# A decoder layer on one core: TensorE's loop of four tiles written out

## The chip, the core and the metric

The kernel runs on one NeuronCore of a Trainium2 chip. The core has five engines, each with a program of its own: TensorE (matmuls into PSUM; PE, with PEld for its weight loads), VectorE (DVE), ScalarE (ACT), GpSimd (POOL), and SyncE (SP), which here only starts DMA transfers. They meet through semaphores: an instruction waits until a semaphore has reached a value, and adds to one when it is done. The metric is the time of one execution on the device, in microseconds.

## The reference

The input `x` has 128 sequences of 64 positions with 128 features; `ctx_1024` has the same shape. Three blocks follow one another, each on a layer norm of `x` and added to it:

```python
def _layernorm(x, axis=-1, eps=1e-05):
    m = jnp.mean(x, axis=axis, keepdims=True)
    v = jnp.var(x, axis=axis, keepdims=True)
    return (x - m) / jnp.sqrt(v + eps)

# self-attention: 16 heads of 64, rotary embedding on q and k, causal mask
x = x + _L0_attn_ref(_layernorm(x, axis=-1), L0_attn_W_qkv, L0_attn_W_out)
# cross-attention to ctx_1024: 16 heads of 8, biases on q, k, v and the output
x = x + _L0_xattn_ref(_layernorm(x, axis=-1), ctx_1024, ctx_1024, L0_xattn_Wq, L0_xattn_bq, L0_xattn_Wk, L0_xattn_bk, L0_xattn_Wv, L0_xattn_bv, L0_xattn_Wo, L0_xattn_bo)
# weights turned to +1 or -1 by sign, times scale, plus bias, clipped to +-100
x = x + _L0_ffn_ref(_layernorm(x, axis=-1), L0_ffn_weights, L0_ffn_scale, L0_ffn_bias)
return x
```

All arrays are float32. The kernel computes the query, key and value projections from a high and a low part of each operand, as three matmuls (lines 393 to 395 and 401 to 403).

## The kernel before, in words

The 8192 rows of `x` are cut into 64 tiles of 128 rows, two sequences each. A tile passes through stages 0 to 7: layer norm and transposition, projections, self-attention scores, their softmax and output, cross-attention, the feed-forward block, the store. The work is a software pipeline. A **step** takes two tiles further by a stage each; in one step TensorE works on tiles of up to six stages. In the names of the code `a2` is the even tile of a step that is at stage 2, `b2` the odd one.

The order of the work is written by hand: each engine has a function `step(s)` in which its operations stand in the order in which the engine does them, each behind waits on semaphores for its operands and for the PSUM buffer that it writes. `read_out` (line 257) finds, from tables of the order in which a PSUM buffer is filled, which earlier reader has to be done.

Steps run from -1 to 37. The function `run` (line 213) writes the first nine and the last eight out one by one, with waits on constants. Steps 8 to 29 are a loop (`Fori`, line 217) of eleven passes with two steps, thus four tiles, in each. In a loop the values to wait for grow from pass to pass, so there they are held in registers, and `Tile.looped` says that a tile's number is such a register. In looped steps a wait that another one implies is left out (`if not a2.looped`). Every engine calls `run(engine, step)`, TensorE in line 692.

The parts of TensorE's step that the text speaks of: `scores` (masks in line 410, then 32 small matmuls in line 422), `attend` (line 431, 32 small matmuls), `cross_scores` (line 446), `cross_attend` (line 456), `transposes` (line 463), `out_proj` (line 438), `projection_t` (lines 393 to 395) and `projection` (lines 401 to 403). Each step begins with `scores` of tile `a2` (line 478) and has a second run of `scores`, `attend` and `cross_scores` in its middle (line 599). On VectorE, line 1016 adds the cross-attention's output to the residual.

Of the kernel before, what the change touches and what calls it, by code (L numbers as in the profile page):

```python
# [32 lines left out]
def decoder_layer(nc, x, ctx_t, w_q, w_k, w_v_in, w_o, c_wq, c_wk, c_wv, c_wo, c_bq, c_bk, c_bv,  # L33
# [3 lines left out]
    LAST_STEP = NT // 2 - 2 + LAST_STAGE  # L37
    LOOP_FROM, LOOP_TO = (LAST_STAGE + 2) // 2 * 2, NT // 2 - 2

    with ExitStack() as ctx:  # L40
# [146 lines left out]
        class Tile:  # L187

            def __init__(self, base, off):  # L190
                self.base, self.off = base, off
                self.looped = not isinstance(base, int)
                self.n = base + off
                whole = off if self.looped else base + off
                self.par, self.upar = whole % 2, whole // 2 % 2

                self.landed = (self.n - self.par) * 8 + 16

                self.through = self.n - self.par + 2
# [5 lines left out]
        class Step:  # L205

            def __init__(self, base, off=0):
                self.base, self.off = base, off

            def tile(self, stage, half):
                return Tile(self.base, self.off + 2 * (1 - stage) + half)

        def run(eng, body, first=-1):
            for s in range(first, LOOP_FROM):
                body(Step(2 * s))
            with eng.Fori(2 * LOOP_FROM, 2 * LOOP_TO - 1, 4) as s:
                body(Step(s, 0))
                body(Step(s, 2))
            for s in range(LOOP_TO, LAST_STEP + 1):  # L220
                body(Step(2 * s))

# [34 lines left out]
        def read_out(held, me, s):  # L257

            for back in range(1, (LAST_STAGE + 1) * len(held)):
                stage, half, done = held[(me - back) % len(held)]  # L260
                tile = Tile(s.base, s.off + 2 * (1 - stage - (len(held) - 1 - me + back) // len(held)) + half)
                if tile.exists():
                    return done, tile.n + 1
            return FIRST_IN[[held is of for of in (in_slot0, in_slot1, in_slot2, in_bank0, in_bank1)].index(True)]
# [33 lines left out]
        def _(sp):  # L298
# [22 lines left out]
            def step(s):  # L321
# [51 lines left out]
                if b2.exists():  # L373
                    sp.wait_ge(d_k1sin, b2.n + 1)
                    sp.sem_inc(s_to_k1)
                    swap(k_swap[1], k_sin[1], k1_swapped)

            run(sp, step)
            for t in (Tile(NT - 2, 0), Tile(NT - 1, 0)):
                sp.wait_ge(y_stored[t.par], t.landed)  # L380

        @block.tensor
        def _(pe):
# [82 lines left out]
            def step(s):  # L466
                a0, b0, a1, b1, a2, b2 = (s.tile(*at) for at in ((0, 0), (0, 1), (1, 0), (1, 1), (2, 0), (2, 1),))
                a3, b3, a4, b4, b5 = (s.tile(*at) for at in ((3, 0), (3, 1), (4, 0), (4, 1), (5, 1),))
                if a2.exists():
                    pe.wait_ge(*read_out(in_slot0, SCORES_A, s))  # L470
                    if not a2.exists(2):
                        pe.wait_ge(act_setup, 1)
                    if not a2.looped:
                        pe.wait_ge(g_q1, a2.through)
                    pe.wait_ge(g_k1, a2.through)
                    pe.sem_inc(t_to_s)
                    masks(scores_psum_a)
                    scores(scores_psum_a, a2).then_inc(t_s, 1)
                if b3.exists():
                    pe.wait_ge(*read_out(in_slot1, ATTEND_B, s))  # L480
                    pe.wait_ge(a_pT, b3.n + 1)
                    pe.sem_inc(t_to_o)
                    attend(attend_psum_b, b3).then_inc(t_o, 1)
                if a3.exists():
                    pe.wait_ge(*read_out(in_slot2, C_SCORES_A, s))
                    pe.wait_ge(a_cq, a3.n + 1)
                    cross_scores(c_scores_psum_a, a3).then_inc(t_cs, 1)
# [196 lines left out]
                if a2.exists():  # L684
# [4 lines left out]
                    pe.wait_ge(a_x1T, a2.n + 1)  # L689
                    mm(c_q_psum_a[:, 0:P], cwq[:], x1nT[a2.par][:], start=True, stop=True).then_inc(t_cq, 1)  # L690

            run(pe, step)

        @block.scalar
        def _(act):
# [5 lines left out]
            def step(s):  # L701
# [136 lines left out]
                if b3.exists():  # L838
# [6 lines left out]
                    last.then_inc(a_ck, 1)  # L845

            run(act, step)

        @block.vector
# [350 lines left out]
```

## Time and profile before

| | us |
|---|---|
| median of 3 runs | 1034.88 |
| lowest and highest of them | 1030.81, 1037.29 |
| the profiled execution | 1040.6 |
| its span, first to last instruction | 1038.7 |
| TensorE's mean granted clock | 0.954 of 2.4 GHz |

The profile is of one execution. The views used below: the page (busy time of each engine, and the span in 40 slices), the list of who waited for whom, the instructions of one source line, the timeline, the busy time in chosen windows, and the DMA queues. Times in the trace are from the span's start. A matmul's end is modelled, and matmuls overlap, so TensorE's busy time counts the time in which at least one is under way. "issue" as a releaser means that the engine waited for nothing that the profile shows.

### The profile page before, as it was taken

What the parts mean: (1) busy time and instruction counts of PE and PEld (TensorE: products, weight loads), DVE (VectorE), ACT (ScalarE), POOL (GpSimd) and SP (SyncE); (2) the same over time, 40 slices, a digit from 0 to 9 for tenths busy, and PEclk for the clock granted to TensorE, in tenths of its full rate; (3) what the DMA queues carried; (4) which work ended last, traced back from release to release, by engine and by line L of the source; (5) the groups of instructions that cost most, each with busy time, mean ns of one, the idle gap of its engine ahead of it and who ended that gap; (6) DMA issues with size and microseconds to landing.
All of it is one profiled execution on the core that took longest, in us unless ns stands there. A gap on an engine that the chain in (4) does not pass through costs nothing.

```text
span 1038.7 us, 43962 instructions
## 1 busy us (share of the span) xinstructions
PE 934.8 (90%) x18386; PEld 824.3 (79%) x18386; DVE 853.9 (82%) x1291; ACT 652.3 (63%) x1350; POOL 809.3 (78%) x968
## 2 busy tenths in 40 slices
PE   5689999999989899798989989899898998999985
PEld 3588888889878688687878878788787887888863
DVE  3789999999869698797987869878797887999862
ACT  2257677767657476575765756656675665676773
POOL 2768898988868688687886868878787886888854
PEclk8999999999989899998998989989998998999997
DMA  4644344434333333433433424334334243344200
GB/s 120 143 109 100 84 95 104 98 86 100 85 87 88 82 81 83 92 82 79 97 80 81 98 61 104 79 76 103 69 91 97 62 99 79 85 97 99 61 15 14
DMA packets 64534, 89.57 MB, mean 86 GB/s; under 512 B 13536, under 2 KB 47456, under 8 KB 64352
## 3 DMA queue, kind: packets, MB, share of 16 engines
q1 hardware_dynamic: 64352, 86.73, 36.4%
q8 instruction: 165, 2.70, 1.1%
q14 instruction: 17, 0.14, 0.0%
HBM read 15.37 MB, written 4.19 MB: 19 GB/s over the span
## 4 chain that ended last, share of the span: by engine, by line
PE 84%; issue 7%; DVE 3%; POOL 2%; ACT 2%; SPq 1%; DMA 1%; POOLq 0%; DVEq 0%
PE slot L463 11%; PE bank L438 10%; PE slot L446 7%; PE slot L431 7%; PE slot L422 6%; PE slot L393 6%; PE slot L394 6%; PE slot L395 6%; PE slot L456 5%; PE slot L401 3%; PE slot L403 3%; PE slot L402 3%; PE slot L410 2%; PE bank L614 1%; PE bank L514 1%
## 5 line engine op out<-in xcount | busy, mean ns | idle before, releaser
L393 PE MATMUL slot<-xnT_hi,w_hi 128*128 128x256 f32 x512 | 156.5, 306 | 7.7 <-POOL xnT_lo L1145 5.1
L394 PE MATMUL slot<-xnT_lo,w_hi 128*128 128x256 f32 x512 | 145.9, 285 | 0.0
L395 PE MATMUL slot<-xnT_hi,w_lo 128*128 128x256 f32 x512 | 145.8, 285 | 0.0
L438 PEld LDWEIGHTS bank<-wo,oT 128*128 128x128 f32 x1024 | 121.8, 192 | 6.1 <-DVE x L916 0.5
L438 PE MATMUL bank<-wo,oT 128*128 128x128 f32 x1024 | 124.7, 275 | 0.3 <-DVE x L916 0.3
L1041 POOL TENSOR_TENSOR rstd<-veps,neg_half 128x1 f32<-128x1 f32 x192 | 105.5, 550 | 15.0
L393 PEld LDWEIGHTS slot<-xnT_hi,w_hi 128*128 128x128 f32 x512 | 99.0, 193 | 9.6 <-issue 6.5
L431 PE MATMUL slot<-pT,v 64*64 64x64 f32 x4096 | 86.8, 231 | 18.8 <-issue 18.0
L1101 POOL TENSOR_TENSOR cprobs<-cexps,cinv 128x1024 f32<-128x1024 f32 x32 | 60.9, 1903 | 49.6 <-DVE cinv L1008 49.3
L394 PEld LDWEIGHTS slot<-xnT_lo,w_hi 128*128 128x128 f32 x512 | 99.3, 194 | 0.0
L395 PEld LDWEIGHTS slot<-xnT_hi,w_lo 128*128 128x128 f32 x512 | 98.8, 193 | 0.0
L431 PEld LDWEIGHTS slot<-pT,v 64*64 64x64 f32 x4096 | 77.0, 146 | 23.5 <-issue 23.4
L857 DVE TENSOR_TENSOR q_sin<-slot,rope_s 128x1024 f32<-128x1024 f32 x64 | 78.0, 1219 | 18.6 <-PE slot L395 18.6
L446 PE MATMUL slot<-ck_j,cqT 32*64 32x256 f32 x1024 | 84.0, 418 | 10.2 <-issue 9.6
L801 ACT COPY oT<-slot 128x1024 f32<-128x1024 f32 x32 | 32.4, 1012 | 90.5 <-PE slot L431 90.5
L1039 POOL TENSOR_TENSOR veps<-mv,eps 128x1 f32<-128x1 f32 x192 | 36.8, 192 | 61.7 <-DVE mv L873 38.2
L422 PEld LDWEIGHTS slot<-k_cos,q_cos 64*64 64x64 f32 x4096 | 78.0, 145 | 5.8 <-issue 1.7
L1117 POOL TENSOR_TENSOR q_cos<-q_cos,q_swap 128x1024 f32<-128x1024 f32 x32 | 75.9, 2371 | 4.1 <-DMA q_swap<-q_sin 4.1
L422 PE MATMUL slot<-k_cos,q_cos 64*64 64x64 f32 x4096 | 78.0, 230 | 0.5 <-issue 0.4
L1055 POOL TENSOR_TENSOR q_cos<-q_cos,q_swap 128x1024 f32<-128x1024 f32 x32 | 76.1, 2379 | 3.0 <-DMA q_swap<-q_sin 3.0
L857 DVE TENSOR_TENSOR q_cos<-slot,rope_c 128x1024 f32<-128x1024 f32 x64 | 77.7, 1214 | 0.0
L857 DVE TENSOR_TENSOR k_cos<-slot,rope_c 128x1024 f32<-128x1024 f32 x64 | 77.7, 1213 | 0.0
(162 smaller groups left out, 2859.5 us busy)
## 6 DMA issues: line engine op xcount, KB each, us to landing
q_swap<-q_sin SPq DMA_DIRECT2D x256, 128.0 KB
k_swap<-k_sin SPq DMA_DIRECT2D x256, 128.0 KB, 2.4
x_in<-in_x SPq DMA_DIRECT2D x64, 64.0 KB, 2.0
x_res<-in_x SPq DMA_DIRECT2D x64, 64.0 KB, 2.8
ctxT<-in_ctx_t SPq DMA_DIRECT2D x64, 64.0 KB, 2.5
out_y<-y SPq DMA_DIRECT2D x64, 64.0 KB, 2.4
probs<-in_w_q SPq DMA_DIRECT2D x1, 512.0 KB, 3.6
probs<-in_w_k SPq DMA_DIRECT2D x1, 512.0 KB, 3.9
```

The costliest lines, as they stand in the source:

```text
L393: mm(cols, hi, hi_x[:], start=True, stop=False)
L394: mm(cols, hi, lo_x[:], start=False, stop=False)
L395: last = mm(cols, lo, hi_x[:], start=False, stop=True)
L422: last = mm(psum[seq(half), col:col + SEQ], q[seq(par), at:at + SEQ], k[seq(par), at:at + SEQ], start=False, stop=True, skip_group_check=True)
L431: last = mm(psum[seq(par), col:col + SEQ], v[t.par][seq(b), head * HD:(head + 1) * HD], pT[t.par][seq(b), par * (PAIRS // 2) + pair // 2, ...
L438: last = mm(psum[:, 0:D], oT[t.par][:, pair, :], wo[:, pair, :], start=pair == 0, stop=pair == PAIRS - 1)
L446: last = mm(to.rearrange("p (j b k) -> p j b k", b=NB, k=SEQ)[:, :, b, :], cqT[t.par][quad(g), seq(b)], ck_j[t.par][quad(g), :, seq(b)], s ...
L463: last = transpose(to, squares_of, ident[:])
L857: return tt(by_head(dst[:], SEQ), by_head(psum[:], SEQ), table[:].unsqueeze(1).broadcast_to([P, H, SEQ]), ALU.mult)
L1041: tt(rstd[k][t.par][:], veps[k][t.par][:], neg_half[:], ALU.pow).then_inc(g_rstd[k], 1)
L1055: tt(q_cos[1][b2.upar][:], q_cos[1][b2.upar][:], q_swap[1][:], ALU.add).then_inc(g_q1, 2)
L1117: tt(q_cos[0][b1.upar][:], q_cos[0][b1.upar][:], q_swap[0][:], ALU.add).then_inc(g_q0, 2)
```

## The change

TensorE no longer calls `run`. Its 39 steps are written out one after the other, with the tile's number a constant in each, so that its waits are on constants. Steps 8 to 29 are still marked as looped, so that the same waits are left out as before. To that end `looped` is a parameter of `Tile` and `Step` instead of being read off the number's type, and `read_out` asks the step for its tile. `run` itself stays as it is for VectorE, ScalarE, GpSimd and SyncE, whose programs are unchanged.

```diff
--- before.py
+++ after.py
@@ -187,11 +187,10 @@
         class Tile:
 
 
-            def __init__(self, base, off):
-                self.base, self.off = base, off
-                self.looped = not isinstance(base, int)
+            def __init__(self, base, off, looped=False):
+                self.base, self.off, self.looped = base, off, looped
                 self.n = base + off
-                whole = off if self.looped else base + off
+                whole = base + off if isinstance(base, int) else off
                 self.par, self.upar = whole % 2, whole // 2 % 2
 
                 self.landed = (self.n - self.par) * 8 + 16
@@ -205,18 +204,18 @@
         class Step:
 
 
-            def __init__(self, base, off=0):
-                self.base, self.off = base, off
+            def __init__(self, base, off=0, looped=False):
+                self.base, self.off, self.looped = base, off, looped
 
             def tile(self, stage, half):
-                return Tile(self.base, self.off + 2 * (1 - stage) + half)
-
-        def run(eng, body, first=-1):
-            for s in range(first, LOOP_FROM):
+                return Tile(self.base, self.off + 2 * (1 - stage) + half, self.looped)
+
+        def run(eng, body):
+            for s in range(-1, LOOP_FROM):
                 body(Step(2 * s))
             with eng.Fori(2 * LOOP_FROM, 2 * LOOP_TO - 1, 4) as s:
-                body(Step(s, 0))
-                body(Step(s, 2))
+                body(Step(s, 0, True))
+                body(Step(s, 2, True))
             for s in range(LOOP_TO, LAST_STEP + 1):
                 body(Step(2 * s))
 
@@ -258,7 +257,7 @@
 
             for back in range(1, (LAST_STAGE + 1) * len(held)):
                 stage, half, done = held[(me - back) % len(held)]
-                tile = Tile(s.base, s.off + 2 * (1 - stage - (len(held) - 1 - me + back) // len(held)) + half)
+                tile = s.tile(stage + (len(held) - 1 - me + back) // len(held), half)
                 if tile.exists():
                     return done, tile.n + 1
             return FIRST_IN[[held is of for of in (in_slot0, in_slot1, in_slot2, in_bank0, in_bank1)].index(True)]
@@ -689,7 +688,9 @@
                     pe.wait_ge(a_x1T, a2.n + 1)
                     mm(c_q_psum_a[:, 0:P], cwq[:], x1nT[a2.par][:], start=True, stop=True).then_inc(t_cq, 1)
 
-            run(pe, step)
+
+            for s in range(-1, LAST_STEP + 1):
+                step(Step(2 * s, 0, LOOP_FROM <= s < LOOP_TO))
 
         @block.scalar
         def _(act):
```

TensorE's program before, at the place where the loop's body ends (the first rows belong to step 9, 11, ... 29; the last one is what follows after the loop's exit; in brackets are the semaphores waited for):

```order
L463 MATMUL slot<-ident,probs 128x128 [waits d_q0]
L463 MATMUL slot<-ident,probs 128x128 x7
L690 MATMUL bank<-x1nT,cwq 128x128 [waits a_x1T]
L217 REGISTER_ALU
L217 COMPARE_AND_BRANCH
L410 MATMUL slot<-mask_bf,ident_bf 64x512 [waits g_k1,a_coT,g_q1]
```

The same place now, between steps 8 and 9, as it stands between all of them (lines are numbered one lower in the changed file, so line 409 is line 410 of before):

```order
L462 MATMUL slot<-ident,probs 128x128 [waits d_q0]
L462 MATMUL slot<-ident,probs 128x128 x7
L689 MATMUL bank<-x1nT,cwq 128x128 [waits a_x1T]
L409 MATMUL slot<-mask_bf,ident_bf 64x512 [waits a_coT,g_k1]
L409 MATMUL slot<-mask_bf,ident_bf 64x512 x3
L421 MATMUL slot<-k_cos_1,q_cos_1 64x64 x32
```

The counter's addition and the branch are gone; the matmuls follow one another.

TensorE's program before, at the loop's first rows, where its body begins:

```order
L217 ISA
L410 MATMUL slot<-mask_bf,ident_bf 64x512 [waits a_coT,g_k1]
L410 MATMUL slot<-mask_bf,ident_bf 64x512 x3
L422 MATMUL slot<-k_cos_1,q_cos_1 64x64 x32
L480 REGISTER_ALU
L431 MATMUL slot<-pT,v 64x64 [waits a_pT]
L431 MATMUL slot<-pT,v 64x64 x31
L485 REGISTER_ALU
L486 REGISTER_ALU [waits d_k0]
L446 MATMUL slot<-ck_j,cqT 64x4x64 [waits a_cq]
L446 MATMUL slot<-ck_j,cqT 64x4x64 x7
```

And the same rows of a looped step now:

```order
L409 MATMUL slot<-mask_bf,ident_bf 64x512 [waits a_coT,g_k1]
L409 MATMUL slot<-mask_bf,ident_bf 64x512 x3
L421 MATMUL slot<-k_cos_1,q_cos_1 64x64 x32
L430 MATMUL slot<-pT,v 64x64 [waits a_pT]
L430 MATMUL slot<-pT,v 64x64 x31
L445 MATMUL slot<-ck_j,cqT 64x4x64 [waits a_cq,d_k0]
L445 MATMUL slot<-ck_j,cqT 64x4x64 x7
```

The register operations are gone (`L217 ISA` is several of them fused in one instruction), the wait for `d_k0` that one of them carried stands at the matmul, and all else is in its old order.

## Rows read from the trace of the kernel before

**Rows 1.** The page: TensorE's busy time, and its granted clock in 40 slices.

```profile
PE 934.8 (90%) x18386; PEld 824.3 (79%) x18386; DVE 853.9 (82%) x1291; ACT 652.3 (63%) x1350; POOL 809.3 (78%) x968
...
PEclk8999999999989899998998989989998998999997
```

**Rows 2.** Waits of TensorE, 257.07 to 925.10 us: total us, times, longest.

```profile
PE slot L410 <- issue: 35.2, 10, 3.8
PE slot L431 <- issue: 13.8, 20, 1.9
PE slot L446 <- issue: 9.2, 11, 1.1
```

**Rows 3.** Instructions of line 217, whole span: duration ns least/median/most, first and last start.

```profile
L217 PEldq FUSED_REGOPS  x11: 41/41/44, 228.7 to 865.5; - x11
...
L217 DVEq COMPARE_BRANCH  x11: 50/56/67, 265.6 to 904.3; - x11
...
L217 POOLq COMPARE_BRANCH  x11: 40/45/45, 273.7 to 912.5; - x11
...
L217 PEldq COMPARE_BRANCH  x11: 83/3967/4187, 286.0 to 924.5; - x11
```

**Rows 4.** TensorE's timeline at the loop's first turn: start us, us, instruction, idle before.

```profile
286.29 0.39 PE L690 MATMUL bank<-x1nT,cwq 128*128 128x128 f32 x2
290.45 0.42 PE L410 MATMUL slot<-mask_bf,ident_bf 64*64 64x512 bf16 x4 [3.77 <-issue]
290.67 1.91 PE L422 MATMUL slot<-k_cos,q_cos 64*64 64x64 f32 x64
...
295.38 1.98 PE L446 MATMUL slot<-ck_j,cqT 32*64 32x256 f32 x16
```

**Rows 5.** Busy time in windows: single steps, the clock's dip, all 21 steps.

```profile
core 0: us, PE busy (x) PEld busy (x) DVE busy (x) ACT busy (x) POOL busy (x), PEclk, DMA share, GB/s
115.77:145.16 29.39, 27.73 (x576) 24.90 (x575) 26.58 (x41) 20.19 (x43) 25.26 (x31) 1.00 0.37 85
145.16:173.12 27.96, 27.55 (x576) 24.75 (x576) 26.49 (x41) 20.20 (x43) 25.20 (x31) 1.00 0.45 102
173.12:201.23 28.11, 27.80 (x575) 24.98 (x575) 26.48 (x41) 20.20 (x43) 25.20 (x31) 1.00 0.42 97
201.23:229.19 27.96, 27.43 (x576) 24.72 (x575) 26.39 (x41) 20.08 (x43) 25.18 (x30) 1.00 0.43 96
229.19:257.07 27.88, 27.47 (x576) 24.77 (x575) 26.40 (x41) 20.19 (x43) 25.23 (x31) 1.00 0.43 98
...
290.45:321.32 30.87, 30.12 (x576) 26.75 (x576) 24.88 (x39) 18.68 (x39) 22.81 (x24) 0.89 0.35 77
...
257.07:925.10 668.03, 609.82 (x12055) 541.15 (x12054) 554.91 (x841) 425.05 (x883) 529.68 (x631) 0.95 0.38 85
...
290.70:297.50 6.80, 6.05 (x149) 4.63 (x142) 2.48 (x3) 1.60 (x3) 1.90 (x1) 0.50 0.46 101
```

**Rows 6.** The same for line 410's instructions alone, the first column its matmuls.

```profile
257.07:925.10 668.03, 18.61 (x168) 5.15 (x168) 0.95 0.38 85
```

**Rows 7.** Waits of TensorE in the five steps, 115.77 to 257.07 us.

```profile
PE slot L431 <- issue: 2.8, 5, 1.3
PE slot L446 <- issue: 0.4, 1, 0.4
```

**Rows 8.** DMA queues, 257.07 to 925.10 us: packets, MB, share of 16 engines.

```profile
q8 instruction: 115, 1.88, 1.3%
```

**Rows 9.** DMA queues, 115.77 to 257.07 us.

```profile
q8 instruction: 23, 0.38, 1.2%
```

**Rows 10.** Waits of VectorE in the step from 229.19 to 257.07 us.

```profile
DVE x L1016 <- PE bank L514: 0.6, 1, 0.6
```

## The prediction

> **What bounds the kernel now.** I read the page first, then who TensorE waits for, then the program's own branch lines, then the work step by step. A step is TensorE's work from one `scores` of an a-tile (line 478) to the next: two tiles, 575 or 576 matmuls.
>
> The page [rows 1] shows TensorE as the busiest engine, 90% of the span, and its granted clock dipping again and again from the twelfth slice on. So TensorE is short of being full, and something slows its clock at intervals.
>
> The waits say what the other 10% is. In the stretch from 257.07 to 925.10 us TensorE waits for no other engine at all; each of its three groups of idle time ends on "issue", time in which it waited for nothing that the profile shows [rows 2]: 35.2 us before the mask matmuls of line 410, ten times, and 13.8 and 9.2 us inside `attend` and `cross_scores`.
>
> Line 217 is the loop itself [rows 3]. TensorE's compare-and-branch takes 3967 ns in the median and 83 ns at the least, the ones of VectorE and GpSimd 56 and 45 ns. The loop makes eleven passes, so its branch is taken ten times and falls through once. The timeline at the first turn [rows 4] shows the consequence: after the step's last matmuls (line 690, from 286.29) nothing for 3.77 us, then the scores group in 1.91 us and `cross_scores` in 1.98 us.
>
> That slowness is the clock. Windows over single steps [rows 5]: the granted clock is 1.00 (2.4 GHz) in the five steps from 115.77 to 257.07, and 0.50 (1.2 GHz) from 290.70 to 297.50, right behind the turn. The step from 290.45 keeps TensorE busy 30.12 us for 576 matmuls; the five steps at full clock keep it busy 27.43 to 27.80 us for the same. What the engine did before the clock fell is the idle 3.77 us; the shorter idle times of the five steps, 1.3 us at the longest [rows 7], left the clock at 1.00.
>
> **The change, part by part.** The waits name the same semaphores at the same matmuls, now against constants; the matmuls stand in the same order; the other four engines' programs are the same row for row. What goes is the loop's control on TensorE.
>
> How long the changed stretch takes now: 257.07 to 925.10 is 668.03 us. It holds 168 mask matmuls [rows 6], eight to a step, so 21 steps of 31.81 us. It is TensorE busy 609.82 us [rows 5] plus idle 35.2 + 13.8 + 9.2 = 58.2 us [rows 2]; the two make the whole.
>
> How long such steps take without a taken branch: the five steps from 115.77 to 257.07 [rows 5] take 29.39, 27.96, 28.11, 27.96 and 27.88 us, mean 28.26; TensorE is busy 27.60 us of that in the mean, and the other 0.66 is the idle of [rows 7], 2.8 + 0.4 us over five steps. The last of the five is already the loop's first half pass.
>
> 1. The taken branches: ten times, 35.2 us in all [rows 2]. All on the path, since no engine makes TensorE wait anywhere in the stretch. **-35.2 us.**
>
> 2. The clock: 609.82 us busy against 21 x 27.60 = 579.6. **-30.2 us.** It goes if the idle times that stay are like those of [rows 7].
>
> 3. The fetch of TensorE's program. The instruction queue moves blocks of 16 KB: 115 in the 21 steps [rows 8], 23 in the five steps [rows 9], 5.5 and 4.6 a step. So the loop never spared a fetch, and written out it needs fewer. In a burst of small matmuls (`scores`, `attend`, `cross_scores`) a block can be used up before the next one has come; that is how I read the "issue" idle inside lines 431 and 446. In the loop it cost 13.8 + 9.2 = 23.0 us. Written out, I take the five steps' 0.66 us a step: 13.9. **-9.1 us.** The ends: 0 a step, if no block comes late, and 1.66 a step, as in the first of the five (29.39 less 27.73). I take the mean because a step is 4.6 blocks and not a whole number of them: the blocks' borders move through the step, and 21 steps meet the bursts at nearly every offset, as the five began to do.
>
> 4. The register arithmetic and the doubled-up waits of the loop body. Price nothing: the step from 229.19 carries all of it and is busy 27.47 us, no more than its neighbours without it [rows 5]. Were each register operation on the path, 15 in a pass at some 41 ns [rows 3] would be 0.6 us a pass, 6.7 us over eleven passes, a gain; no row suggests a loss, as the straight steps have every wait on a constant already, and more waits than the loop keeps.
>
> 5. The other engines. Their loops turn in about 0.05 us [rows 3], so none has a stall of TensorE's kind. They must now keep a step of 28.3 us instead of 31.8. In the step from 229.19, in which all of them are inside their loops, VectorE is busy 26.40 of 27.88 us and GpSimd 25.23 [rows 5], and VectorE still waits for TensorE, as in its 0.6 us before line 1016 [rows 10]. The cover is thin, some 1.4 us a step, but it holds. VectorE is what comes next.
>
> Sum: 35.2 + 30.2 + 9.1 = 74.5 us, or directly 668.03 - 21 x 28.26. The 257 us ahead of the stretch and the 114 us behind it stay. The profiled execution took 1040.6 us; 1040.6 - 74.5 = 966.1. The median of the three timed runs, 1034.88, lies 5.7 us under that execution, and I take this off too: 960.4, so **960 us**.
>
> Two rules of the Trainium skill speak against parts of this. Its page "Advanced Engine Details and Errata" (Control Flow Timing) gives a compare-and-branch about 108 ns. By that figure ten turns would cost 1.1 us, and the change would be worth next to nothing; VectorE's and GpSimd's branches stay even below it, and TensorE's 3967 ns [rows 3] does not. Its page "Runtime: NRT & Kernel Launch" (Instruction fetch mechanics) says that a program is streamed in blocks of 256 instructions and that crossing into the next block is mostly hidden. By that rule term 3 would be the full 23.0 us and the sum 88.4, as in rival A; the idle inside lines 431 and 446 [rows 7] speaks against it here. The same section says that a taken branch whose target is not at hand stalls on a fetch, and that agrees with rows 3.
>
> **Rivals.**
>
> A. No late blocks. If the written-out program's blocks come in time in every burst, a step is its 27.60 us: 21 x 27.60 = 579.6, 88.4 us less than now, 946. For it: the loop's own turns set where blocks begin, and most bursts of the five steps have no stall, six in all [rows 7]. Against it: these six fell in straight code. Chance 0.09.
>
> B. Another engine becomes the bound. VectorE is busy 26.40 to 26.6 us a step; if the short waits between engines leave it 90% of a step at best, a step is 29.4, which is also the worst of the five. 21 x 29.4 = 617.4, a gain of 50.6, and 984 us. For it: 95% busy in the step from 229.19 has little room, and the turns so far let the others catch up every two steps. Against it: four straight steps in a row held 28 us with TensorE waiting for nobody. Chance 0.10.
>
> C. The idle at the turn isn't the branch's: the mask matmuls there also wait for `g_k1` and `a_coT`, and if these were late they would still be, at about 1035. Against it: the same waits cost nothing in the five steps, and the branch's own row is 3.9 us long. Chance 0.03.
>
> D. Slower: the fetch becomes the bound. Each block is then fetched late by itself. The longest single stall in straight code is 1.3 us [rows 7]; at 4.6 blocks a step that is 6.0 us, a step of 33.6, 21 of them 705.6, 37.6 more than now: 1072 us. It decides from (31.81 - 27.60) / 4.6 = 0.92 us a block on. For it: every stall of [rows 7] falls in a burst of small matmuls, where the program runs fastest. Against it: 23 blocks in the five steps cost 3.2 us together, 0.14 each. Chance 0.04.
>
> **How the numbers follow.** The forecast as worked out, 0.74; A 0.09, B 0.10, C 0.03, D 0.04. Its own range is a step of 27.9 (the best of the five) to 28.8 (halfway from their mean to the worst): 952 to 972. The range for 8 in 10 takes in A and most of the way to B, with 2 us to spare below: 944 to 982. A measurement of this kernel tells about 1% from no change, 10 us here. Forecast, A and B are all faster by more, 0.93; C is within, 0.03; D is slower, 0.04.
>
> **What would show it.** Right: no idle of 3 us before line 410's matmuls; a granted clock of 1.00 from about 40 us to the tail; steps of 27.9 to 29 us with "issue" idle left in the bursts alone, about 14 us over the 21 steps; VectorE near 93% in them; some 97 instruction blocks in the 21 steps instead of 115. Wrong: TensorE's waits naming VectorE or GpSimd in the middle of the run (B), the clock still dipping to 0.50 between steps (term 2), "issue" idle well above 0.66 us a step (term 3, and D at its end), or none (A).

## The result, and the profile of the changed kernel

| us | before | changed |
|---|---|---|
| median of 4 runs each | 1033.68 | 971.68 |
| lowest and highest | 1030.81, 1037.29 | 969.24, 973.77 |
| the profiled execution | 1040.6 | 971.33 |
| its span | 1038.7 | 969.5 |
| mean granted clock | 0.954 | 0.987 |

The changed kernel takes 0.9398 of the time before (95% interval 0.9359 to 0.9436), 62.0 us less. 960 was forecast, with a range of 944 to 982.

In the rows below, line 409 has the masks, 421 `scores`, 430 `attend`, 445 `cross_scores`, 462 `transposes`; VectorE's lines are one higher than before.

The page of the changed kernel, its lines for TensorE's busy time and granted clock, to be held against [rows 1]:

```profile
PE 907.3 (94%) x18386; PEld 805.1 (83%) x18386; DVE 854.6 (88%) x1291; ACT 650.6 (67%) x1350; POOL 807.8 (83%) x968
...
PEclk9899999999999999999999999999999999999996
```

The same 18386 matmuls keep TensorE busy 27.5 us less, and the dips of the clock are gone from the third slice to the last but one.

The 21 steps that stood between 257.07 and 925.10 us before now stand between 259.82 and 857.34. Busy time in that window and in two single steps of the changed kernel, with the columns of [rows 5]:

```profile
259.82:857.34 597.52, 580.38 (x12055) 521.17 (x12055) 555.50 (x841) 423.15 (x883) 528.60 (x631) 1.00 0.42 95
345.66:372.86 27.20, 27.20 (x575) 24.64 (x574) 26.36 (x41) 20.16 (x43) 25.15 (x31) 1.00 0.46 104
372.86:402.36 29.50, 27.79 (x575) 24.97 (x574) 26.49 (x41) 20.07 (x43) 25.21 (x30) 1.00 0.38 87
```

597.52 us in place of 668.03, 28.45 a step in place of 31.81, the granted clock at 1.00 (2.4 GHz). The steps are not alike: the one from 345.66 has no idle time at all, the next one 1.7 us of it. Who TensorE waits for in the same window, to be held against [rows 2] (total us, times, longest):

```profile
PE slot L430 <- issue: 13.5, 18, 1.3
PE slot L445 <- issue: 2.8, 5, 0.9
PE slot L421 <- issue: 0.4, 1, 0.4
PE bank L618 <- issue: 0.2, 1, 0.2
```

The 35.2 us before the masks are gone. What is left, 16.9 us, lies in the bursts of small matmuls but for 0.2. The timeline at the place of the loop's first turn, against [rows 4]:

```profile
288.25 0.39 PE L689 MATMUL bank<-x1nT,cwq 128*128 128x128 f32 x2
288.57 0.41 PE L409 MATMUL slot<-mask_bf,ident_bf 64*64 64x512 bf16 x4
288.81 1.10 PE L421 MATMUL slot<-k_cos,q_cos 64*64 64x64 f32 x64
```

The masks follow at once, and the 64 matmul records of `scores` take 1.10 us where they took 1.91 behind the turn. The instruction queue in the window moves 96 blocks instead of the 115 of [rows 8]:

```profile
q8 instruction: 96, 1.57, 1.2%
```

VectorE is busy 555.50 of 597.52 us, 93%, and waits for TensorE, not the other way round. Its waits in the window, of the kind of [rows 10]:

```profile
DVE x L1017 <- PE bank L513: 12.1, 13, 1.4
DVE x L917 <- PE bank L613: 10.9, 13, 1.5
DVE q_sin L858 <- PE slot L394: 8.1, 21, 0.5
```

### The profile page after: what moved, and what is told of

Its sections match the earlier page's. It is cut to its first block, busy times and chain, and to the rows that moved or that the text cites. A ratio compares the mean times of both kernels' runs of the same rounds, so it can differ in the third digit from the quotient of the medians.

```text
span 969.5 us, 43851 instructions
## 1 busy us (share of the span) xinstructions
PE 907.3 (94%) x18386; PEld 805.1 (83%) x18386; DVE 854.6 (88%) x1291; ACT 650.6 (67%) x1350; POOL 807.8 (83%) x968
## 4 chain that ended last, share of the span: by engine, by line
PE 88%; DVE 3%; issue 3%; POOL 2%; ACT 2%; SPq 1%; DMA 1%; POOLq 0%; DVEq 0%
PE slot L462 11%; PE bank L437 11%; PE slot L430 7%; PE slot L445 7%; PE slot L421 6%; PE slot L392 6%; PE slot L393 6%; PE slot L394 6%; PE slot L455 5%; PE slot L400 3%; PE slot L402 3%; PE slot L401 3%; PE slot L409 2%; PE bank L613 1%; PE bank L563 1%
## 5 line engine op out<-in xcount | busy, mean ns | idle before, releaser
L430 PE MATMUL slot<-pT,v 64*64 64x64 f32 x4096 | 79.4, 219 | 18.0 <-issue 16.9
L430 PEld LDWEIGHTS slot<-pT,v 64*64 64x64 f32 x4096 | 70.3, 135 | 22.0 <-issue 21.6
L1062 POOL TENSOR_TENSOR probs<-exps,pinv 128x1024 f32<-128x1024 f32 x32 | 61.0, 1905 | 25.2 <-DVE pinv L948 24.7
L858 DVE TENSOR_TENSOR k_sin<-slot,rope_s 128x1024 f32<-128x1024 f32 x64 | 77.6, 1213 | 0.1
L445 PE MATMUL slot<-ck_j,cqT 32*64 32x256 f32 x1024 | 73.6, 388 | 4.3 <-issue 3.7
L1070 POOL TENSOR_TENSOR k_cos<-k_cos,k_swap 128x1024 f32<-128x1024 f32 x32 | 76.9, 2403 | 0.6 <-DMA k_swap<-k_sin 0.6
L1130 POOL TENSOR_TENSOR k_cos<-k_cos,k_swap 128x1024 f32<-128x1024 f32 x32 | 76.1, 2379 | 0.7 <-DMA k_swap<-k_sin 0.7
```

The source lines that it names most:

```text
L430: last = mm(psum[seq(par), col:col + SEQ], v[t.par][seq(b), head * HD:(head + 1) * HD], pT[t.par][seq(b), par * (PAIRS // 2) + pair // 2, ...
L445: last = mm(to.rearrange("p (j b k) -> p j b k", b=NB, k=SEQ)[:, :, b, :], cqT[t.par][quad(g), seq(b)], ck_j[t.par][quad(g), :, seq(b)], s ...
L858: return tt(by_head(dst[:], SEQ), by_head(psum[:], SEQ), table[:].unsqueeze(1).broadcast_to([P, H, SEQ]), ALU.mult)
L1070: tt(k_cos[1][b2.upar][:], k_cos[1][b2.upar][:], k_swap[1][:], ALU.add).then_inc(g_k1, 2)
L1130: tt(k_cos[0][b1.upar][:], k_cos[0][b1.upar][:], k_swap[0][:], ALU.add).then_inc(g_k0, 2)
```

## The experiments

Theory F: the 62 us are the ten taken branches, the slow clock behind them and the loop's late blocks. Later theories bear on what the stops do to the clock and on where blocks come late. The runs came in batches, and the kernel before, timed with each batch, had medians of 1030.96 to 1037.2 us; so ratios go by the runs of the same batch, and times are compared between experiments only where they differ by more than that.

### One turn

TensorE's loop has ten steps in a pass and two passes: one taken branch, and ten steps of code in the loop. The register waits are back.

```diff
-            for s in range(-1, LAST_STEP + 1):
-                step(Step(2 * s, 0, LOOP_FROM <= s < LOOP_TO))
+            for s in range(-1, LOOP_FROM):
+                step(Step(2 * s))
+            with pe.Fori(2 * LOOP_FROM, 2 * (LOOP_TO - 2) - 1, 20) as s:
+                for k in range(10):
+                    step(Step(s, 2 * k, True))
+            for s in range(LOOP_TO - 2, LAST_STEP + 1):
+                step(Step(2 * s, 0, s < LOOP_TO))
```

> TensorE's loop again, but with ten steps in a pass: two passes, so one taken turn, then steps 28 and 29 written out. The waits of 20 of the 22 steps are on registers as before. Theory F (a taken turn stops TensorE until its program has been fetched from the new place, and the clock falls behind the stop; each turn costs (1033.7 - 971.7) / 10 = 6.2 us): 971.7 + 6.2 = 978 us, TensorE idle once for 3 to 4 us before the masks, one dip of the granted clock. Rival W (the waits against registers and the register arithmetic cost the time, turn or no turn): 20/22 of the 62 us remain, 1028 us.

Measured: 982.17 us, ratio 0.9481 [0.9415, 0.9547], 10.5 us above the changed kernel. The loop's branch and the timeline at the turn:

```profile
L694 PEldq COMPARE_BRANCH  x2: 82/2230/4379, 517.1 to 809.4; - x2
```

```profile
517.36 0.39 PE L689 MATMUL bank<-x1nT,cwq 128*128 128x128 f32 x2
521.82 0.64 PE L409 MATMUL slot<-mask_bf,ident_bf 64*64 64x512 bf16 x4 [4.07 <-issue]
522.22 1.95 PE L421 MATMUL slot<-k_cos,q_cos 64*64 64x64 f32 x64
523.92 0.63 PE L430 MATMUL slot<-pT,v 64*64 64x64 f32 x11
525.07 1.76 PE L430 MATMUL slot<-pT,v 64*64 64x64 f32 x53 [0.52 <-issue]
```

The two branches are one of 4379 ns, taken, and one of 82 ns that falls through. Eleven matmuls into `attend` a second, shorter stop follows, and the bursts take half as long again and more. So the cost sits at the turn: 4.1 us of stop, 0.5 of the second, and some 4 of slow clock, as TensorE is busy 8.46 of the 8.98 us from 521.82 to 530.80 at a clock of 0.50, which at 1.00 would take about half. That leaves some 2 us of the 10.5 for the register arithmetic and register waits between turns and for all else, no more than the kernel's own runs differ by (978.37 to 984.76 us).

### Four turns

As above with four steps in a pass and five passes.

```diff
+            with pe.Fori(2 * LOOP_FROM, 2 * (LOOP_TO - 2) - 1, 8) as s:
+                for k in range(4):
```

> TensorE's loop with four steps in a pass: five passes, four taken turns, steps 28 and 29 written out. Theory F: 971.7 + 4 x 6.2 = 996.5 us, four stops of 3 to 4 us, four dips of the clock. Rival W: 1028 us, as with one turn, since as many steps wait on registers.

Measured: 997.92 us, ratio 0.9647 [0.9584, 0.9711], 6.6 us a turn above the changed kernel. With ten turns it is 62.0 / 10 = 6.2. Rival W, which wanted 1028 us with one turn and with four, is out. The waits of TensorE have

```profile
PE slot L409 <- issue: 14.1, 4, 4.0
```

that is, 3.5 us for each of four turns, as in [rows 2]. The rest of a turn's price, some 3 us, is put down to slow clock and the second stop. Besides the four turns the clock fell once more, to 0.50 for 3.4 us from 318.3, behind an idle time of 1.59 us inside `attend` and without any turn.

### A hint at the loop's head

The loop of before, ten turns and register waits, with an instruction at the head of each pass that announces the backward branch.

```diff
-            run(pe, step)
+            for s in range(-1, LOOP_FROM):
+                step(Step(2 * s))
+            with nc.Fori(2 * LOOP_FROM, 2 * LOOP_TO - 1, 4, engines=[pe.engine], hint_back_edge=True) as s:
+                step(Step(s, 0, True))
+                step(Step(s, 2, True))
+            for s in range(LOOP_TO, LAST_STEP + 1):
+                step(Step(2 * s))
```

```profile
L694 PEldq BRANCH_PREFETCH_HINT  x11: 36/40/50, 230.8 to 833.7; - x11
...
L694 PEldq COMPARE_BRANCH  x11: 88/1627/1961, 289.3 to 892.0; - x11
```

```profile
PE slot L430 <- issue: 26.8, 21, 1.9
PE slot L409 <- issue: 13.1, 10, 1.7
PE slot L445 <- issue: 8.4, 11, 1.1
...
PE slot L421 <- issue: 5.3, 3, 4.4
```

The hint cuts the branch from 3967 to 1627 ns, not to below 1 us as theory F had it, and the stop before the masks from 3.5 to 1.3 us. The granted clock fell at one turn only, to 0.50 from 597.2 to 600.6, and TensorE is busy 585.08 us over the 21 steps, nearly the changed kernel's 580.38. But idle time comes back elsewhere: late blocks in `attend` and `cross_scores` cost 35.2 us there, where the changed kernel has 16.9 and the loop of before 23.0. Of it, 14.9 us stand in `attend` right behind the ten turns, where the loop of before has 6.9. A stop of 4.4 us stands at the loop's end. So the expectation held nearly for the clock and failed for the fetch: with the target announced, the branch is shorter, but the block behind the target comes no sooner. The stop in `attend` ends 2.7 to 3.3 us into the step, against 2.8 to 3.5 in the loop of before, and at the full clock the bursts reach it earlier and wait longer.

### All engines written out

VectorE, ScalarE, GpSimd and SyncE lose their loops as well.

```diff
-            for s in range(-1, LOOP_FROM):
-                body(Step(2 * s))
-            with eng.Fori(2 * LOOP_FROM, 2 * LOOP_TO - 1, 4) as s:
-                body(Step(s, 0, True))
-                body(Step(s, 2, True))
-            for s in range(LOOP_TO, LAST_STEP + 1):
-                body(Step(2 * s))
+            for s in range(-1, LAST_STEP + 1):
+                body(Step(2 * s, 0, LOOP_FROM <= s < LOOP_TO))
```

> All five engines' programs written out, not TensorE's alone. Theory F: the other engines turn their loops in about 0.05 us, so nothing is left to gain, 972 us plus or minus 4. Rival E (the other engines' loops, with their register waits, are what now bounds a step): below 965 us. Rival G (five programs that are streamed come into each other's way): above 980 us, with more late blocks on TensorE than 0.8 us a step.

Measured: 971.09 us, ratio 0.9374 [0.931, 0.9438], the changed kernel's time. The other engines' loops cost the kernel nothing that can be measured, and five written-out programs do not hinder one another: rivals E and G are out.

### A stop without a branch

The changed kernel with 75 semaphore increments on TensorE where the ten turns stood. Nothing waits on that semaphore (the line that makes it is left out here).

```diff
+                if LOOP_FROM < s < LOOP_TO and s % 2 == 0:
+                    for _ in range(75):
+                        pe.sem_inc(t_idle)
```

> The written-out program with 75 increments of an unused semaphore on TensorE ahead of steps 10, 12, ... 28: ten stops without any branch, of some 75 x 0.05 us less the work still queued, so about 3.3 us each. Theory F2 (the stop itself brings the clock down, whatever makes it): ten dips of the granted clock to 0.50 behind the stops, and 972 + 33 of stops + 30 of slow clock = 1035 us. Rival T (the slow clock belongs to the taken turn, not to the idle time): clock at 1.00 throughout, 972 + 33 = 1005 us.

Measured: 1104.75 us, ratio 1.0668 [1.0592, 1.0743]. The stop was mis-sized: an increment took longer than expected, and the ten stops are three times a turn's. TensorE's wait, and the window over the 21 steps:

```profile
PE slot L409 <- issue: 109.2, 10, 11.1
```

```profile
259.20:986.00 726.80, 600.13 (x12058) 539.16 (x12058) 555.85 (x841) 423.45 (x883) 529.67 (x631) 0.92 0.34 78
```

Still, TensorE is busy 600.13 us, 19.8 more than the changed kernel, for the same matmuls, with the mean granted clock at 0.92 and no branch in TensorE's program. That speaks for F2, but its size cannot be compared with a turn's.

### Shorter stops

24 increments, then 29, at the same places.

```diff
-                    for _ in range(75):
+                    for _ in range(24):
```

> The changed kernel with 24 semaphore increments on TensorE at the ten places where the loop's turns stood, no branch: at the 0.146 us each that 75 of them took, a stop of some 3.5 us, as long as a turn's. Theory F2 (a stop of that length lowers the granted clock, whatever makes it): 972 + 10 x 3.5 + 25 to 30 of half-speed matmuls = about 1033, with ten dips of the clock. Rival T (the clock falls for the taken branch only): 972 + 35 = 1007, granted clock 1.00 in the stretch.

Measured: 1014.89 us, ratio 0.9795 [0.9738, 0.9852], 43 us above the changed kernel. TensorE's stops, the windows right behind one of them, and the 21 steps:

```profile
PE slot L409 <- issue: 30.7, 10, 3.1
```

```profile
413.60:417.00 3.40, 3.40 (x119) 3.25 (x121) 1.01 (x1) 0.00 (x0) 0.00 (x0) 0.50 0.36 88
417.00:420.00 3.00, 3.00 (x49) 2.20 (x45) 2.53 (x5) 2.54 (x6) 2.54 (x3) 1.00 0.60 130
258.50:897.20 638.70, 591.28 (x12060) 532.39 (x12062) 556.47 (x841) 423.56 (x883) 528.95 (x632) 0.98 0.39 89
```

Behind the stop of 3.05 us the clock is at 0.50, as behind a turn, and back at 1.00 for the next window. It fell so behind nine of the ten stops. T, under which it would have stayed up, is out. But TensorE is busy only 10.9 us more than in the changed kernel (591.28 less 580.38), where F2 wanted 25 to 30. So the next run made the stops as long as the turns':

> The changed kernel with 29 increments in place of 24 at the ten places of the loop's turns, so that each stop is about 3.7 us, the length of a turn's, where 24 gave 3.05. Theory F3 (how long a stop is decides how much slow clock follows, whatever makes it): TensorE busy some 25 us over the changed kernel's in the 21 steps, against 11 with stops of 3.05 us and 29 in the kernel before; 972 + 37 + 25 = about 1034. Rival T2 (a taken branch costs more clock than a plain stop of the same length): busy 11 us more again, 972 + 37 + 11 = about 1020.

Measured: 1023.12 us, ratio 0.9908 [0.9875, 0.9941].

```profile
PE slot L409 <- issue: 38.7, 10, 4.0
```

```profile
261.60:908.40 646.80, 596.92 (x12059) 535.29 (x12062) 555.98 (x841) 424.22 (x883) 529.74 (x631) 0.97 0.38 88
```

Busy 16.5 us more than the changed kernel, now with the clock down behind all ten stops: more than T2's 11, less than F3's 25. A stop alone accounts for 16.5 of the 29.4 us by which TensorE was busier before.

### A second stop

Behind nine of the ten turns before, a further stop of 0.3 to 1.9 us followed 1.5 to 2.7 us into the step, inside `attend`, at eight of them while the clock was low; it is in the timeline of the one-turn kernel above. To the kernel with 29 increments this adds five in `attend` (the lines that pass `stop` on are left out here).

```diff
+                            if stop and (pair, par, b) == (2, 1, 1):
+                                for _ in range(5):
+                                    pe.sem_inc(t_idle)
```

> The kernel with ten stops of 3.8 us on increments, and five more increments (about 0.65 us) after eleven of attend's matmuls in the same ten steps, where each turn of the loop but one was followed by a second stop of 0.3 to 1.9 us, 6.9 us in all ten. Theory G (the second stop, while the clock is still low, is what kept it low longer behind a turn): TensorE busy some 29 us over the changed kernel's in the 21 steps, as in the kernel before, against 16.5 with the first stop alone; 1023 + 6.5 + 12 = about 1041. Rival K (the second stop does nothing to the clock, and a taken branch has an effect of its own): 1023 + 6.5 = about 1030, busy 16.5 us more.

Measured: 1030.16 us, ratio 0.9986 [0.9952, 1.0019]. The time is K's, but the edit did not do what it was to do. A timeline behind one of the stops (line 433 is `attend` here):

```profile
417.57 0.64 PE L409 MATMUL slot<-mask_bf,ident_bf 64*64 64x512 bf16 x4 [3.80 <-issue]
417.97 1.95 PE L421 MATMUL slot<-k_cos,q_cos 64*64 64x64 f32 x64
419.68 2.27 PE L433 MATMUL slot<-pT,v 64*64 64x64 f32 x64
```

`attend` shows no idle time inside, here and behind the nine other stops; its 64 records only run longer, 2.27 us, where they took 1.95 at the low clock without the five increments. These also stand after 22 of the trace's records and not after 11, since each matmul of the program has two. TensorE is busy 599.38 us in the 21 steps, 19.0 more than in the changed kernel, between K's 16.5 and G's 29. So the run is inconclusive on the second stop.

The trace of the kernel before says more. Its one turn without a second stop, at 482.92, has the clock at 0.50 for 6.8 us, as long as most of the others, which speaks against theory G. What differs is how long the clock stays low: 3.4 to 10.2 us behind a turn, 71.7 us behind all ten, against 3.4 or 6.8 us behind a plain stop of 3.9 us, 44.4 behind all ten. What keeps it low for longer behind a turn stays open.

### Where a step falls in its blocks

In the changed kernel a looped step is 1161 instructions of TensorE, counted over the trace's own rows. 21 of them are 24381, and 96 blocks were fetched, 254 to a block. The Trainium skill's page "Runtime: NRT & Kernel Launch" (Instruction fetch mechanics) puts 256 instructions into a block, and the trace agrees. Numbered from the first instruction and taken modulo 256, all 32 idle times on "issue" in the changed kernel's middle (85 to 900 us) fall on 192 or 193: at the border of a block and nowhere else. The step from 345.66 begins at number 67 of 256 and has no idle time, the next at 204 and has 1.7 us: each step begins 137 further on in its block. Counted from the border, these two begin at about slot 131 and slot 12 of a block.

The first try jumps at the start of each step to a fixed slot of a block, over the instructions between (they are not run), 128 as the good place and 4 as the bad one.

```diff
+                if s > 0:
+                    pe.addr_align(256, offset=128, max_nops=0)
```

> The written-out program with each step's first instruction put at slot 128 of a block of 256 instructions (the gap ahead of it is jumped over), so that the block borders fall behind the first 128 instructions of scores and attend and the burst is split over two blocks; of the written-out run's steps those that began near there had no late block. Theory B (the issue idle in the bursts is a block of the program that comes late because the burst used up the one before it): the 21.6 us of it over the run nearly all go, 951 us, between 948 and 956. Rival H (the idle has another cause, such as the transfers beside it): 972 us. Rival J (a jump over the gap costs like a taken turn): 37 times 4 us, above 1100 us.

> The same with each step's first instruction at slot 4 of a block, so that the first block of a step holds scores and attend almost whole. In the written-out run the steps that began near there had 1.7 to 2.0 us of late blocks. Theory B: some 27 full steps x 1.9 = 51 us instead of 21.6: 1001 us. Rival H: 972 us, as with the other slot.

Measured: 1022.08 us, ratio 0.9881 [0.9797, 0.9964], for slot 128, and 1036.22 us, ratio 1.0018 [0.9978, 1.0058], for slot 4. All theories missed both. The timeline of the kernel with slot 128 at a step's start:

```profile
392.89 0.41 PE L409 MATMUL slot<-mask_bf,ident_bf 64*64 64x512 bf16 x4
393.13 1.09 PE L421 MATMUL slot<-k_cos,q_cos 64*64 64x64 f32 x59
396.71 0.34 PE L421 MATMUL slot<-k_cos,q_cos 64*64 64x64 f32 x5 [2.49 <-issue]
```

Four masks and 59 records of `scores`, with a weight load each, are 126 instructions: the idle time stands at the border of the block, 3.8 us after the jump into it. 30 such stops cost 56.6 us in the whole span, and behind ten of them, of 2.05 to 2.49 us, the clock fell to 0.50 for 3.4 us as well. With slot 4 the stops in `attend` cost 48.0 us, and 33.8 more stand before the masks, at the jump. That suggests theory B2: a block can be used some 3.5 us after the one ahead of it was entered. A jump into the middle of a block takes away that lead, and so do 256 instructions that all lie in a burst.

### The jump moved into the slow part of a step

A step's Q0 projection, 224 instructions ahead of the next step's start, is made of long matmuls. With the jump there to slot 160, the next step begins at slot 128; with slot 36, at slot 4.

```diff
+                    if a2.exists():
+                        pe.addr_align(256, offset=160, max_nops=0)
```

> The changed kernel, with TensorE's program jumping ahead to slot 160 of its block of 256 instructions just before each step's Q0 projection, in the part of a step whose matmuls are long, so that each next step starts in the middle of a block and no block is entered late at a step's start. Theory B2 (a block is usable about 3.5 us after the block ahead of it was entered, and is late only if that one is used up sooner): the issue idle of the changed kernel, 21.6 us, nearly all goes, 952 us (948 to 958). Rival J2 (a jump itself costs some 2 us wherever it stands, as in the kernel that jumped at each step's start): about 1020. Rival H (late blocks have nothing to do with where a step's instructions fall): 972.

> As the kernel that jumps before the Q0 projection, but to slot 36, so that each next step starts near the head of a block and its scores and attend fill one whole block. Theory B2: some 1.9 us of late block in each of 27 steps, 51 us in place of the 21.6 of the changed kernel, about 1000 us. Rival H: 972. Rival J2: about 1020 as its sister.

Measured with slot 160: **949.71 us, ratio 0.9159 [0.9114, 0.9204]**, faster than both kernels. With slot 36: 1004.72 us, ratio 0.9681 [0.9632, 0.9729]. Both are as B2 expected, to within 5 us, and against H and J2. Of slot 160, the waits of TensorE over 21 steps (one row), the window, and the timeline at a step's start:

```profile
PE slot L421 <- issue: 1.0, 2, 0.6
```

```profile
257.00:832.90 575.90, 574.51 (x12059) 519.17 (x12059) 555.20 (x841) 423.95 (x883) 528.64 (x630) 1.00 0.43 99
```

```profile
421.60 0.41 PE L409 MATMUL slot<-mask_bf,ident_bf 64*64 64x512 bf16 x4
421.84 1.49 PE L421 MATMUL slot<-k_cos,q_cos 64*64 64x64 f32 x64
423.12 1.16 PE L430 MATMUL slot<-pT,v 64*64 64x64 f32 x64
```

A step takes 27.42 us, and TensorE is idle for 1.4 us of all 21. The border now falls near the end of `scores`, where the matmuls run 1.49 us instead of 1.10 and no idle time is named. VectorE is busy 555.20 of 575.90 us, 96%, and still its largest wait in the window is for TensorE:

```profile
DVE q_sin L860 <- PE slot L394: 7.6, 21, 0.4
```

Of slot 36, the timeline at a step's start and the window over 21 steps:

```profile
415.38 0.41 PE L409 MATMUL slot<-mask_bf,ident_bf 64*64 64x512 bf16 x4
415.62 1.10 PE L421 MATMUL slot<-k_cos,q_cos 64*64 64x64 f32 x64
416.55 1.03 PE L430 MATMUL slot<-pT,v 64*64 64x64 f32 x57
418.98 0.34 PE L430 MATMUL slot<-pT,v 64*64 64x64 f32 x7 [1.39 <-issue]
```

```profile
266.20:888.20 622.00, 584.51 (x12055) 525.88 (x12054) 556.45 (x841) 422.98 (x883) 529.10 (x630) 0.99 0.40 91
```

The block that holds `scores` and most of `attend` is entered just ahead of 415.38 and used up in some 2.2 us; the next is there 3.6 us after the step's start, nearly the delay of 3.8 us behind the jump above. The two kernels have the same instructions and differ in one number, and 55 us lie between them.

## Why the prediction was right, and where it was not

Over the 21 steps 70.5 us went (668.03 less 597.52), where 74.5 were forecast.

**Term 1, the taken branches.** 35.2 us forecast, and 35.2 went: TensorE has no idle time before the masks in the window. The kernels with one and four turns give 4.1 and 3.5 us a turn for the stop, so it is the turn's. Rival C falls.

**Term 2, the clock.** 30.2 us forecast, 29.4 measured (609.82 less 580.38), and its condition held: no idle time that is left is above 1.3 us, and the clock stays at 1.00. The reason given, that the idle time at the turn brings the clock down, is shown in part: plain stops do it without a branch, for 10.9 us at ten times 3.05 us and 16.5 us at ten times 3.9 us, though the turns' own stops are no longer than 3.8. The remaining 13 us of the ten turns' slow clock are not explained: the clock stays low longer behind a turn (71.7 us against 44.4 in ten), and no run shows why.

**Term 3, the fetch: mis-sized.** The loop's 23.0 us became 16.9, not 13.9: 0.80 us a step where 0.66 was taken from the five straight steps, so 6.1 us came in place of 9.1. The blocks' borders do move through the step, 137 instructions at a time, and the late blocks are all at them; but five steps were too few for the mean. 96 blocks were fetched, 97 forecast.

**Term 4, the register arithmetic.** Nothing forecast: TensorE is busy 27.64 us a step with it gone, against the 27.60 of the straight steps before, and the kernel with one turn, which has it in 20 of the 22 looped steps, is at most some 2 us slower beside its turn.

**Term 5, the other engines.** The cover held. VectorE is at the 93% named, TensorE waits for no engine in the 21 steps, and writing the others out changed nothing. Rival B's step of 29.4 us, VectorE at 90% at best, falls: with the jump in the slow part the step is 27.42 us and VectorE at 96%.

**The rest of the kernel.** It did not quite stay. The stretch begins 2.75 us later (259.82), and what lies behind it is 1.4 us shorter, 112.2 against 113.6.

**The step that failed most** is the last one: 5.7 us were taken off because the profiled execution before lay that far above its median. The sum against its own time was 966.1, and the changed kernel's execution took 971.33, 5.3 more, which is the misses above (3.0, 0.8 and 1.3). But that execution lies 0.3 us under its median, not 5.7 over. The excess of one execution goes to whatever part varies from run to run; if the change removes that part, nothing is left to take off. The record suggests that it was the slow clock. The kernel before took 1024.51 to 1042.87 us over all its timed runs, the changed one 969.24 to 973.77. The profiled execution had a mean granted clock of 0.954, where 53 timed runs of that kernel have a median of 0.963; the four of them at 0.954 or below took 1038.98 to 1041.40 us, about what the profiled one took. With one trace of before, that the turns' part of it varied is argued and not shown. So 971.68 is 11.7 above the forecast, 5.7 of it by this step, and it stands at the upper end of the forecast's own range, 952 to 972.

**Rivals A and D.** A (no late blocks, 946 us) did not come with the change, and came with the jump in the slow part: 949.71. There TensorE's busy time fell too, from 580.38 to 574.51, below the 27.60 a step on which A was worked out; a likely reason, not shown, is that short waits inside a burst count as busy. D (every block late) falls; even with the bad slot only the borders in bursts come late.

**The rules that spoke against it.** The Trainium skill's page "Advanced Engine Details and Errata" (Control Flow Timing) has some 108 ns for a compare-and-branch. The measurement decides: 4379 ns for the one taken turn of the one-turn kernel, 82 for the one that falls through. The Trainium skill's page "Runtime: NRT & Kernel Launch" (Instruction fetch mechanics) has the crossing into the next block mostly hidden. Here the trace agrees outside the bursts, and for nearly all of the kernel with slot 160 (1.0 us of idle on "issue" in 21 steps); in the bursts of the changed kernel it does not, with 16.9 us. The same section's rule that a taken branch to a target not at hand stalls on a fetch agrees with the hint's run, where the branch fell from 3967 to 1627 ns.

## What to carry to other kernels

Look for the branch of TensorE's loop in the rows of the loop's line: where the branch takes microseconds when it is taken, price a turn by its stop, its slow clock and the late block behind it (6.2 to 10.5 us here), and write the loop out if the other engines can follow. Then look at the "issue" idle time that is left: if it recurs in bursts of small matmuls, number the instructions modulo the block and move a border out of the burst, by a jump that itself stands among long matmuls. When forecasting, hold the sum against the profiled execution's own time, and take that execution's distance from the median off only for parts that stay.

## What the runs showed of the hardware that was not expected

- All 32 idle times on "issue" in the middle of the changed kernel stand at block borders. In the two timelines with jumps a block came 3.6 and 3.8 us after the one ahead was entered, so what decides is how long a block lasts: one that lies in a burst is used up in some 2.2 us. One number in the program, 160 or 36, was worth 55 us.
- A jump forward is cheap by its own row (170 ns in the median with slot 160) and dear by what follows it: 56.6 us for 30 stops when it stood ahead of a burst.
- The branch hint took 22 us off the stops (35.2 to 13.1) and 24.7 off the busy time (609.82 to 585.08), and was worth 18 us in all. Late blocks in the 21 steps took 12.2 back (23.0 to 35.2), and the part behind the loop, with its stop of 4.4, some 8 (113.6 to 121.7); most of what is left of the difference is that the profiled execution before lay above its median.
- Semaphore increments in a row on TensorE start 151 ns apart in the median, though the row of each is 51 ns long: 75 of them made a stop of 10.9 us, 24 one of 3.1 and 29 one of 3.9.
- In the kernel with the hint, the stops before the masks (1.3 us in the mean, 1.7 at the longest) left the granted clock at 1.00 at nine turns of ten. With slot 128, ten of the 30 stops, each of 2.05 to 2.49 us, brought it to 0.50. Plain stops of 3.05 us did so nine times in ten, and of 3.9 us ten times in ten.
